# Attention scores in units of two PSUM banks and two row groups, with one step moved from GpSimd to ScalarE

### What is the reference?

```python
h = concat([cls, einsum('bsd,hd->bsh', patches, W) + b]) + pos
x = layernorm(h)
Q, K, V = x @ q_proj + q_bias, x @ k_proj + k_bias, x @ v_proj + v_bias   # 8 heads, d_k = 16
S = einsum('bhqk,bhmk->bhqm', Q, K) / 4
h = h + transpose(einsum('bhqm,bhmk->bhqk', softmax(S), V)) @ out_w.T
y = layernorm(h)
h = h + gelu(y @ tril(W1).T + b1) @ tril(W2).T + b2
```

### What was edited?

- The two banks of SA become one tensor of two banks, and so do those of ST. A unit now holds two heads j (two row groups of 32 partitions), one in each bank; an image has 4 units of each kind.
- Inside a unit the products alternate between the two row groups.
- One maximum and one exponential read both banks (2 x 396 columns). TensorE may start a unit only when the one before it has been read whole; before, it could be one unit ahead.
- The last step of `k_lo` (scale and bias, 20 calls) moves from GpSimd to ScalarE.
- Dense products (512 columns, results unused) may be put into the layer norm bank, the QKV bank and the feed-forward bank when those are free; 43 are added so, and there are 11 fewer of the kind at the start and the end.
- All five engines have new orders of calls. The counts of all other calls are the same.

```diff
-        bank = [ctx.enter_context(nc.psum_tensor(f"bank{n}", [128, 512], F32)) for n in range(8)]
-        LN, FFN, PV, QKV = bank[0:4]
-        SA, ST = bank[4:6], bank[6:8]
+        LN, FFN, PV, QKV = [ctx.enter_context(nc.psum_tensor(s, [128, BANK], F32)) for s in ("ln", "ffn", "pv", "qkv")]
+        SA, ST = [ctx.enter_context(nc.psum_tensor(s, [128, 2 * BANK], F32)) for s in ("sa", "st")]
...
+        def both_banks(pair, rows):
+
+            return pair[0:rows, :].rearrange("p (j c) -> p j c", j=2)[:, :, 0:G * W]
...
-            def low_part_of_k(n, g, m=None):
-
-                at = columns(m, 1)
-                pool.wait_ge(k_raw_ready, qk_nth(n, g, m))
-                nc.gpsimd.tensor_scalar(k_lo[n % NQ][:, at, g, :], k_raw[:, g, at, :], mask_lo, max_row[g],
-                                        ALU.mult, ALU.add).then_inc(k_lo_ready, 1)
...
+            def low_part_of_k(n, g, m=None):
+
+                at = columns(m, 1)
+                act.wait_ge(k_raw_ready, qk_nth(n, g, m))
+                nc.scalar.activation(k_lo[n % NQ][:, at, g, :], k_raw[:, g, at, :], ACT.Identity,
+                                     bias=max_row[g], scale=mask_lo).then_inc(k_lo_ready, 1)
...
             def exp(n, m, u):
 
-                kt, j = divmod(u, Q4)
-                act.wait_ge(score_t_done, 16 * n + 8 * m + u + 1)
+                kt, jp = divmod(u, 2)
+                act.wait_ge(score_t_done, 16 * n + 8 * m + 2 * u + 2)
                 if u == 0:
                     upto(act, pv_done, 2 * n + m - 1)
                     if n == 0 and m == 1:
                         act.wait_ge(early_hop[1][1], 16 * (SHIFTS - 1))
-                nc.scalar.activation(probs[m][0:KEYS[kt], kt, j, :], ST[u % 2][0:KEYS[kt], 0:G * W], ACT.Exp,
+                nc.scalar.activation(probs[m][0:KEYS[kt], kt, 2 * jp:2 * jp + 2, :], both_banks(ST, KEYS[kt]), ACT.Exp,
                                      scale=DK ** -0.5).then_inc(exp_ready, 1)
...
             def maximum(n, m, u):
 
 
-                qt, j = divmod(u, Q4)
+                qt, jp = divmod(u, 2)
                 rows = TILE[qt][1]
-                dve.wait_ge(score_done, 16 * n + 8 * m + u + 1)
+                dve.wait_ge(score_done, 16 * n + 8 * m + 2 * u + 2)
                 if u == 0:
                     upto(dve, max_t_done, 2 * n + m - 1)
-                nc.vector.reduce_max(row_max[m][0:rows, qt, 32 * j + DK:32 * j + DK + G],
-                                     SA[u % 2][0:rows, 0:G * W].rearrange("p (g t) -> p g t", g=G)[:, :, 0:SEQ],
-                                     AX.X).then_inc(max_ready, 1)
+                nc.vector.reduce_max(
+                    row_max[m][0:rows, qt, 64 * jp:64 * jp + 64].rearrange("p (j c) -> p j c", j=2)[:, :, DK:DK + G],
+                    both_banks(SA, rows).rearrange("p j (g t) -> p j g t", g=G)[:, :, :, 0:SEQ],
+                    AX.X).then_inc(max_ready, 1)
...
             def scores(n, m, u):
 
-                unit = 16 * n + 8 * m + u
-                qt, j = divmod(u, Q4)
+                unit = 8 * n + 4 * m + u
+                qt, jp = divmod(u, 2)
                 t0, rows = TILE[qt]
-                r = slice(32 * j, 32 * j + 32)
                 if u == 0:
                     pe.wait_ge(q_hl_ready, qk_nth(n, G - 1, m))
                     pe.wait_ge(k_hi_ready, qk_nth(n, G - 1, m))
-                upto(pe, max_ready, unit - 1)
+                upto(pe, max_ready, unit)
                 for g in range(G):
-                    last = mm(SA[u % 2][0:rows, g * W:(g + 1) * W], q_hl[n % NQ][r, m, g, t0:t0 + rows],
-                              k_hi[n % NQ][r, m, g, :], start=True, stop=True)
-                last.then_inc(score_done, 1)
+                    for b in range(2):
+                        r = slice(32 * (2 * jp + b), 32 * (2 * jp + b) + 32)
+                        c = slice(BANK * b + g * W, BANK * b + (g + 1) * W)
+                        last = mm(SA[0:rows, c], q_hl[n % NQ][r, m, g, t0:t0 + rows], k_hi[n % NQ][r, m, g, :],
+                                  start=True, stop=True)
+                        if g == G - 1:
+                            last.then_inc(score_done, 1)
...
             def scores_t(n, m, u):
 
 
-                unit = 16 * n + 8 * m + u
-                kt, j = divmod(u, Q4)
+                unit = 8 * n + 4 * m + u
+                kt, jp = divmod(u, 2)
                 t0, rows = TILE[kt][0], KEYS[kt]
-                r = slice(32 * j, 32 * j + 32)
                 if u == 0:
                     pe.wait_ge(k_lo_ready, qk_nth(n, G - 1, m))
                     pe.wait_ge(q_max_ready, 2 * n + m + 1)
-                upto(pe, exp_ready, unit - 1)
+                upto(pe, exp_ready, unit)
                 for g in range(G):
-                    c = slice(g * W, (g + 1) * W)
-                    mm(ST[u % 2][0:rows, c], k_hi[n % NQ][r, m, g, t0:t0 + rows], q_hl[n % NQ][r, m, g, :],
-                       start=True, stop=False)
-                    last = mm(ST[u % 2][0:rows, c], k_lo[n % NQ][r, m, g, t0:t0 + rows], q_max[m][r, c],
-                              start=False, stop=True)
-                last.then_inc(score_t_done, 1)
+                    for b in range(2):
+                        r = slice(32 * (2 * jp + b), 32 * (2 * jp + b) + 32)
+                        c = slice(BANK * b + g * W, BANK * b + (g + 1) * W)
+                        mm(ST[0:rows, c], k_hi[n % NQ][r, m, g, t0:t0 + rows], q_hl[n % NQ][r, m, g, :],
+                           start=True, stop=False)
+                    for b in range(2):
+                        r = slice(32 * (2 * jp + b), 32 * (2 * jp + b) + 32)
+                        c = slice(BANK * b + g * W, BANK * b + (g + 1) * W)
+                        last = mm(ST[0:rows, c], k_lo[n % NQ][r, m, g, t0:t0 + rows], q_max[m][r, g * W:(g + 1) * W],
+                                  start=False, stop=True)
+                        if g == G - 1:
+                            last.then_inc(score_t_done, 1)
...
+            def warm_products(psum, count):
+
+                for _ in range(count):
+                    mm(psum, warm_r[:, 0:128], warm_r[:, :], start=True, stop=True)
...
+            def ln_fill(n, count):
+
+                pe.wait_ge(k_one_ready, ln_count(n) if n > EARLY else ln_nth(n - 1, 0))
+                warm_products(LN[:, :], count)
+
+            def q_fill(n, count):
+
+                pe.wait_ge(v_ready, n)
+                warm_products(QKV[:, :], count)
+
+            def ffn_fill(n, count):
+
+                if n == 0:
+                    pe.wait_ge(k_one_ready, ln_count(EARLY))
+                upto(pe, out_ready, n)
+                warm_products(FFN[:, :], count)
...
-            scores_t(5, 0, 5); scores(6, 0, 0); ffn2(3, 0); ffn2(3, 1); turn_back(4, 1); scores_t(5, 0, 6)
-            scores(6, 0, 1); scores_t(5, 0, 7); scores(6, 0, 2); turn_xhat(0, 7); transpose_max(5, 1); project_out(4)
-            scores(6, 0, 3); scores_t(5, 1, 0); scores(6, 0, 4); scores_t(5, 1, 1); weigh_v(5, 0, 0); weigh_v(5, 0, 1)
...
+            scores(6, 0, 0); project_out(4); turn_xhat(0, 7); scores(6, 0, 1); scores_t(5, 1, 0); weigh_v(5, 0, 0)
+            weigh_v(5, 0, 1); scores(6, 0, 2); scores_t(5, 1, 1); turn_output(5, 0); project_k(7); scores_t(5, 1, 2)
+            scores(6, 0, 3); project_q(7); turn_back(5, 0); scores_t(5, 1, 3); transpose_max(6, 0); turn_xhat(1, 4)
+            scores(6, 1, 0); scores_t(6, 0, 0); weigh_v(5, 1, 0); scores(6, 1, 1); scores_t(6, 0, 1); weigh_v(5, 1, 1)
+            scores(6, 1, 2); scores_t(6, 0, 2); ffn1(4); turn_output(5, 1); scores(6, 1, 3); project_v(7)
+            turn_back(5, 1); ffn2(4, 0); ffn2(4, 1); transpose_max(6, 1); scores_t(6, 0, 3); scores(7, 0, 0)
...
+            project_out(5); q_fill(8, 1); scores(7, 0, 1); q_fill(8, 1); scores_t(6, 1, 0); weigh_v(6, 0, 0)
+            weigh_v(6, 0, 1); scores_t(6, 1, 1); scores(7, 0, 2); turn_output(6, 0); q_fill(8, 1); scores_t(6, 1, 2)
+            scores(7, 0, 3); q_fill(8, 1); turn_xhat(1, 5); turn_back(6, 0); scores_t(6, 1, 3); scores(7, 1, 0)
```

More of the change, by code:

```diff
@@ L743, in _ @@
-            add_max(7, 0); maximum(7, 1, 1); maximum(7, 1, 2); maximum(7, 1, 3); maximum(7, 1, 4); divide(6, 1)
-            output(5); maximum(7, 1, 5); maximum(7, 1, 6); maximum(7, 1, 7); residual(6); add_max(7, 1)
+            statistics(0, 0, 0); place(0, 1); statistics(0, 0, 1); normalise(0, 0, 0); normalise(0, 0, 1)
+            spread_q(0, 0, 0); pack_early(1, 0, 0); pack_early(1, 1, 0); spread_q(0, 1, 0); spread_k(0, 0, 0)
+            spread_q(0, 0, 1); spread_k(0, 1, 0); spread_q(0, 1, 1); spread_k(0, 0, 1); maximum(0, 0, 0)
@@ new lines, in _ @@
+            spread_k(0, 1, 1); place(1, 0); statistics(0, 1, 0); maximum(0, 0, 1); maximum(0, 0, 2); place(1, 1)
+            maximum(0, 0, 3); statistics(0, 1, 1); maximum(0, 1, 0); add_max(0, 0); maximum(0, 1, 1)
```

(48 more changed lines are left out.)

282 lines of the change are left out of this document (101 added, 181 removed).

### What does the profiler show before the change?

The page is one execution under the profiler, slowest core; times in us unless marked ns, Lnnn a source line. Parts: engine busy times, 40 slices in busy tenths (PEclk is TensorE's granted clock), DMA queues, the critical chain, the costliest instruction groups (busy, mean ns, idle before and its releaser), DMA issues.

```text
span 238.4 us, 5714 instructions; the slowest of 8 cores (234.2 to 238.4 us)
## 1 busy us (share of the span) xinstructions
PE 221.8 (93%) x2140; PEld 175.0 (73%) x2140; DVE 159.3 (67%) x464; ACT 138.1 (58%) x275; POOL 137.2 (58%) x145
## 2 busy tenths in 40 slices
PE   7998789999999983999998899999999999999994
PEld 5876657889878853977796779778888676676662
DVE  4446796362768891678869587678689968674081
ACT  2322614162665661397558565966875995985711
POOL 0003759389458994959875958724971832804240
PEclk9999995665999995899999999999999999999999
DMA  6969898795720997762873220200002000011011
GB/s 90 123 164 133 141 121 122 180 143 86 158 26 21 126 140 109 120 116 53 106 140 51 57 60 3 79 0 3 3 0 72 0 4 4 0 33 37 3 34 34
DMA packets 16765, 17.25 MB, mean 72 GB/s; under 512 B 1620, under 2 KB 14536, under 8 KB 16738
## 3 DMA queue, kind: packets, MB, share of 16 engines
q1 hardware_dynamic: 16738, 16.89, 41.7%
HBM read 8.48 MB, written 1.61 MB: 42 GB/s over the span
## 4 chain that ended last, share of the span: by engine, by line
PE 47%; POOL 17%; DMA 11%; issue 10%; DVE 6%; SPq 4%; ACT 4%; POOLq 0%
PE bank L770 8%; POOL x_stage L319 6%; PE bank L879 6%; PE bank L861 5%; PE bank L833 5%; DMA pixels<-in_x 5%; DMA pixels_beside<-in_x 4%; DMA x_pack<-x_stage 3%; PE bank L863 3%; PE bank L932 3%; PE bank L914 3%; PE bank L892 3%; POOL q_hl L369 2%; POOL rstd L333 2%; SPq L274 2%
## 5 line engine op out<-in xcount | busy, mean ns | idle before, releaser
L620 DVE TENSOR_REDUCE row_max<-bank 100x2 fp32r<-100x394 f32 (+1 forms) x128 | 68.4, 560 | 21.2 <-PE bank L833 20.8
L482 ACT ACTIVATE probs<-bank 100x396 f32<-100x396 f32 (+1 forms) x128 | 60.0, 498 | 29.4 <-PE bank L863 28.6
L333 POOL TENSOR_TENSOR rstd<-var,neg_half 100x4 f32<-100x4 f32 (+1 forms) x19 | 17.5, 921 | 64.2 <-DVE var L582 64.0
L770 PE MATMUL bank<-wtok_sb,x_pack 126*100 126x128 f32 (+1 forms) x320 | 46.9, 305 | 6.8 <-DMA x_pack<-x_stage 5.7
L770 PEld LDWEIGHTS bank<-wtok_sb,x_pack 126*100 126x100 f32 (+1 forms) x320 | 42.4, 191 | 9.4 <-DMA x_pack<-x_stage 4.6
L861 PE MATMUL bank<-q_hl,k_hi 32*100 32x198 f32 (+1 forms) x256 | 47.6, 291 | 0.7 <-ACT probs L482 0.5
L833 PE MATMUL bank<-k_hi,q_hl 32*98 32x198 f32 (+1 forms) x256 | 46.0, 291 | 2.2 <-DVE row_max L620 1.4
L863 PE MATMUL bank<-q_max,k_lo 32*100 32x198 f32 (+1 forms) x256 | 41.5, 252 | 0.0
L861 PEld LDWEIGHTS bank<-q_hl,k_hi 32*100 32x100 f32 (+1 forms) x256 | 31.8, 160 | 12.7 <-ACT probs L482 4.8
L319 POOL COPY x_stage<-pixels 84x980 f32<-84x980 f32 (+1 forms) x18 | 31.5, 1764 | 7.1 <-DMA pixels<-in_x 3.7
L833 PEld LDWEIGHTS bank<-k_hi,q_hl 32*98 32x98 f32 (+1 forms) x256 | 28.6, 165 | 9.4 <-DVE row_max L620 3.4
(11 more groups left out here) (76 smaller groups left out, 346.8 us busy)
## 6 DMA issues: line engine op xcount, KB each, us to landing
pixels<-in_x SPq DMA_DIRECT2D x42, 150.1 KB
x_pack<-x_stage SPq DMA_DIRECT2D x26, 162.4 KB
x_pack<-x_stage SPq DMA_DIRECT2D x14, 129.9 KB
pixels_beside<-in_x SPq DMA_DIRECT2D x6, 150.1 KB
out<-out_sb SPq DMA_DIRECT2D x7, 100.0 KB
out<-out_sb SPq DMA_DIRECT2D x7, 96.0 KB
x_pack<-probs SPq DMA_DIRECT2D x2, 162.4 KB
wtok_sb<-in_wtok SPq DMA_DIRECT2D x1, 315.0 KB
```

What stands on the lines that cost most here:

```text
L333: nc.gpsimd.tensor_tensor(rstd[i][:, at], var[i][:, at], neg_half[:, at], ALU.pow)\
L482: nc.scalar.activation(probs[m][0:KEYS[kt], kt, j, :], ST[u % 2][0:KEYS[kt], 0:G * W], ACT.Exp, scale=DK ** -0.5).then_inc(exp_ready, 1)
L620: nc.vector.reduce_max(row_max[m][0:rows, qt, 32 * j + DK:32 * j + DK + G], SA[u % 2][0:rows, 0:G * W].rearrange("p (g t) -> p g t", g=G)[ ...
L770: last = mm(psum[0:rows, c:c + D], x_pack[n % 2][0:k, m, t, t0:t0 + rows], wtok_sb[0:k, t, :], start=t == 0, stop=t == STEPS - 1)
```

### What were the times without the change?

| | |
|---|---|
| time, median of 3 runs | 241.02 us (238.91 to 241.55) |
| profiled execution | 240.46 us, span of its slowest core 238.4 us |
| spans of the 8 cores | 234.2 to 238.4 us, mean granted clock 0.943 to 0.971 |
| busy, TensorE products | 221.8 us (93% of the span) |
| busy, VectorE / ScalarE / GpSimd | 159.3 / 138.1 / 137.2 us |
| row maxima (128 on VectorE) | 68.4 us |
| exponentials (128 on ScalarE) | 60.0 us |
| granted TensorE clock, 40 to 60 us | 0.60 |
| share of the 16 DMA engines, 10 to 40 us / 140 us to the end | 0.84 to 0.92 / 0.01 to 0.09 |

### Faster or slower?

Change in run time: -4.7%.

The changed kernel takes 230.7 us (median of 4, 227.93 to 231.97) against 241.07 us for the kernel before on the same chip: a ratio of 0.953, 95% interval 0.9435 to 0.9625. The ratio compares only executions in which neither die (half of the chip) ran at a lower clock than the other, so it is not the quotient of the two medians. The spans of the cores in the profiled execution are 222.9 to 229.2 us; before, 234.2 to 238.4 us.

What follows compares the result with a forecast made beforehand. The prediction took TensorE to bound the stage that the change acts on. From 241 us it took 12 for TensorE, added 3 for the lost buffer and took 2 for GpSimd: some 230 us, between 219 and 243.

Steps and rivals of the forecast that it cites:

- TensorE's term: Score products: alternating row groups takes 15 to 20 us from TensorE's stream, 10 to 14 us of it behind 100 us.
- the start: Before 100 us: arriving pixels and a clock of 0.60 share the bound, so the change brings little there.
- The readers: Maxima and exponentials over two banks: save roughly 9 us of VectorE and some 10 us of ScalarE.
- The lost second buffer: Units can't be filled while the one before is read: a 0.5 us gap per maximum, returning 2 to 4 us.
- GpSimd's relief: Chain before 140 us, said to be limited by GpSimd: moving the k_lo step to ScalarE gains 2 us.

### Why was the prediction right, and where it missed?

**The main cause: score products on TensorE overlap more, because a unit holds two row groups.** Between the weighted sums of image 3 and image 11 the kernel went from 85.0 to 78.7 us (core 5), at the full clock. With every score product put into one row group, so that none can overlap and the heads of the other row groups are left out, the kernel before takes 100.3 us there and the changed kernel 100.1 us. The lead is gone (at an equal clock of 0.98 the changed kernel is even some 1.5 us slower there, and why is open), and the 384 score products of the stretch (26.9 us of TensorE's stream before, 19.7 us after) account for it. That is the larger part of the gain: 6.3 us of 8.7 on that core. Of the 7.2 us of stream, some 5.7 come from the form of the unit, as equally long runs of 12 score products cost 0.78 us before and 0.57 us after; the rest comes mostly from the orders of calls, which leave fewer score products in short runs. This split is read from the two traces; no run put the new units into the old orders.

**The total.** Forecast 230 us, measured 230.7 us. The split of it was less right than the sum, and that the sum came out so closely is in part luck: TensorE's term was put at 12 us and gave 6 to 7 in the middle, and the start was put at next to nothing and gave 4.

**TensorE's time: right mechanism, size too large.** Forecast was that alternating row groups would take 15 to 20 us from TensorE's stream, 10 to 14 us of them behind 100 us, at 55 to 65 ns a product instead of 84. The 84 ns were the average over all products of a window, not the price of a score product. The kernel before already had 70 ns on average, since a unit of one kind often overlapped with its neighbour of the other kind; after, it is 51 ns. So the new price is below the forecast, but the old one was too: 7.2 us of stream and 6.3 us of time in the stretch that holds half of the images' score products, and some 2 us of stream behind it.

**The alternation isn't needed.** With the products of one row group all ahead of the other's, the kernel took 230.2 us, and the two groups still started side by side. It is enough that two row groups stand behind one another in TensorE's order, with free banks. The Trainium skill, page "TensorE: Matmul & The Clock Gate", section "The mechanism", says that products of distinct row groups run concurrently, their starts some 4 ns apart; this case's traces agree, with most pairs 0 to 6 ns apart in the changed kernel and 6 to 15 ns without the alternation. The same section says that products never start out of program order. Here the trace without alternation shows a product of the second row group starting ahead of three that the program has before it, and for the starts the measurement decides.

**The readers: right price of one read, saving too large, nearly worthless in time.** A maximum over two banks was forecast at 980 ns and took 978. But the maxima as a whole went from 68.4 to 62.5 us where 9 us were to be saved, and the exponentials from 60.0 to 53.2 us where 10 were, since two reads of one bank each overlap when they follow one another: such a pair of maxima ends after 1.04 us and not after 1.12. And with each unit read by two instructions again the kernel took 230.7 us, and the stretch 79.2 instead of 78.7 us. VectorE and ScalarE have slack. The Trainium skill, page "TensorEngine Tiling (Array Packing)", section "PSUM Bottleneck", says that reading PSUM may become the bottleneck after a fourfold speedup of TensorE by tiling. Here the score products came only from 70 to 51 ns, and the 0.5 us says that it has not. The step of k_lo costs 709 ns on ScalarE where 500 was forecast, and that too is lost in slack.

**The lost second buffer: forecast 2 to 4 us, not seen in the middle.** In the middle stretch the gaps between starts of products beyond 0.26 us add up to 3.9 us before and 3.7 us after. The orders put other work where a bank is being read.

**GpSimd's relief: forecast 2 us by moving the step of k_lo, wrong cause.** With that step back on GpSimd the kernel took 229.3 us, no more than without the move. The rows that the prediction named for GpSimd as the limit before 140 us hold no group of GpSimd, so that step had nothing under it.

**The start: forecast "little", measured 4 us.** This step of the prediction failed. The first product of the weighted sum of image 3 starts at 98.0 instead of 102.4 us (mean of the cores). In the kernel before TensorE waits 3.9 to 4.7 us on every core for pixels of pair 4, and the granted clock between 80 and 100 us is 0.83. In the changed kernel that wait is gone, and the clock there is 1.00 on four cores, 0.92 on one and 0.83 on three; from the weighted sum of image 0 to that of image 3 the four take 34.3 to 35.5 us and the three 37.3 or 37.4, against 40.9 to 41.7 before.

Two parts of the new orders bear on it. The new order of loads alone, in the kernel before, brings the wait down to 0.7 to 1.4 us and the way from image 0 to image 3 from 41.3 to 37.0 us, but it makes image 0 3.8 us later and loses more behind image 3: 247.7 us in all, 2.7% slower. The third copy of the pixels of pair 4 stands behind other work on GpSimd in the kernel before. With only that copy moved back to such a place in the changed kernel, TensorE waits 2.4 us for normalised tokens and 1.6 us for exponentials (core 5), the clock between 80 and 100 us is 0.83 to 0.92, the way takes 40.2 us instead of 35.8, and the kernel takes 232.9 us, 2.2 us more. The copy alone doesn't do it: moved forward in the kernel before, it left image 3 at 102.4 us, with a wait of 1.2 us elsewhere and a stretch at half the clock. The dense products seem to help as well: without them the kernel took 232.9 us with lower clocks, which leans to 2 us but is not settled. So the gain of the start belongs to the orders of several engines together; which calls besides these it needs wasn't tried.

**The end** gives 1.4 us back, from the weighted sum of image 11 on (48.2 to 49.6 us). Its cause is open. Without the dense products the rest takes 49.0 to 50.0 us, so they are at most a small part. The lost second buffer may be the cause: with the dense products out, so that the wait can be seen, TensorE waits some 1.5 us there for exponentials to be read out before the products that refill their banks, where the kernel before waits 0.5 us. No run tested it.

### What carries over to other kernels?

Where products use 32 of 128 rows, put units of different row groups next to one another in TensorE's order, each with its own bank, and count the start-to-start spacing of the products rather than the busy share: it went from 70 to 51 ns while the share stayed at 93 to 94%. A single removal that changes nothing doesn't clear a mechanism: check in the trace that the removal took it away, and if not, make a change that rules it out in both kernels. In a kernel with orders of its own on five engines, moving one copy by 6 or 7 us cost 2 us in one set of orders and brought nothing forward in the other, and a new order of loads shortened one stretch by 4 us and lost 6 us in the total: follow where each stretch begins, and not only the total.

### What did the runs show of the hardware that was not expected?

- Products of two row groups ran side by side even where three products of the first stood between their first ones in the program; starts 13 ns apart.
- Score products in a single row group cost 110 ns on average. Neighbours start 0.09 us apart, also from one unit to the next, but a product of another kind starts 0.18 us behind the last score product of a run.
- Two reads of PSUM right behind one another overlap: two maxima of 561 ns each, over one bank each, end after 1.04 us, and two exponentials of 499 ns after 0.89 us.
- With all score products in one row group TensorE counted as busy for 37.99 of 40 us at a granted clock of 0.70 (core 3 of the kernel before so treated, 240 to 280 us), so a busy record alone did not go with the full clock.
- On ScalarE the last step of k_lo (128 x 396 elements from SBUF to SBUF, with a scale and a bias for each partition) takes 709 ns, the copy that makes k_hi, of the same size and without them, some 530 ns, and an exponential of 100 x 396 elements out of PSUM 498 ns.
